# Layer-0 edges: a quarter of the outer product moved from VectorE to ScalarE

### What does this kernel compute?

```python
msg = jnp.concatenate([m0, m1.reshape(e, 96)], axis=-1)
agg = jax.ops.segment_sum(msg, row, num_segments=n)
a0 = agg[:, :64]                      # sums of scalar messages
xs = node_features[:, :64]            # scalar features of the node
...
u0 = jnp.einsum('nu,nv,uvw->nw', xs, a0, Wu_ss) * INV64 + ...
```

### What does the change do?

The first quarter of the outer product is no longer one VectorE multiplication with `a0` read from PSUM. It is 16 ScalarE copies of `a0` from SBUF, each of 64 columns and scaled by one column of `xs`, in four portions of four. They stand in ScalarE's step between the copies of halves 3 and 4, 4 and 5, 6 and 7, and between the root of the norm and half 8. TensorE's turns of halves 0 and 1 wait for the new piece, and one wait for the old piece goes.

```diff
+                    def columns(t, first):
+                        n, b = t.rows, t.slot
+                        if first == 0:
+                            act.wait_ge(q["a_out"], t.n + 1)
+                            if positive((t.n - 1) * HALVES + 2):
+                                act.wait_ge(q["half_turned"], (t.n - 1) * HALVES + 2)
+                        for u in range(first, first + 4):
+                            ins = nc.scalar.activation(outer_a[0:n, S * u:S * u + S], a0[0:n, b, :], ACT.Copy, scale=xs[0:n, b, u:u + 1])
+                        if first == 12:
+                            ins.then_inc(q["act_piece"], 1)
...
                             nc.scalar.copy(e.R[0:n, b, 0:S], psU[0:n, P:P + S]).then_inc(q["u0"], 1)
+                        if t4_:
+                            columns(t4_, 0)
                         if t5_:
                             half(t5_, 4)
+                        if t4_:
+                            columns(t4_, 4)
+                        if t5_:
                             half(t5_, 5)
...
                         if t5_:
-                            for h in range(6, 8):
-                                half(t5_, h)
+                            half(t5_, 6)
+                        if t4_:
+                            columns(t4_, 8)
+                        if t5_:
+                            half(t5_, 7)
                         t = tile(2)
                         if t:
                             norm.root(act, t)
+                        if t4_:
+                            columns(t4_, 12)
                         if t5_:
                             for h in range(8, HALVES):
                                 half(t5_, h)
...
                         if h < 2:
-                            pe.wait_ge(q["dve_piece"], t.n + 1)
-                            source = outer_d[0:n, :]
+                            pe.wait_ge(q["act_piece"], t.n + 1)
+                            source = outer_a[0:n, :]
...
                             pe.wait_ge(q["a_out"], t4_.n + 1)
-                            pe.wait_ge(q["dve_piece"], t4_.n + 1)
                             pe.sem_inc(pe_passed, 1)
...
-                        t4_ = tile(4)
-                        if t4_:
-                            n, b = t4_.rows, t4_.slot
-
-                            dve.wait_ge(q["a_out"], t4_.n + 1)
-
-                            if positive((t4_.n - 1) * HALVES + 2):
-                                dve.wait_ge(q["half_turned"], (t4_.n - 1) * HALVES + 2)
-                            nc.vector.tensor_tensor(outer_d[0:n, :].rearrange("p (u v) -> p u v", v=S), repeat(xs[0:n, b, 0:16], 2, S),
-                                                    repeat(psM[0:n, 2 * P:2 * P + S], 1, 16), ALU.mult).then_inc(q["dve_piece"], 1)
```

More of the change, by code:

```diff
@@ L1583, in layer0_edges @@
                 ak = sb("ak", [P, NB, 3, S])
-                outer_p, outer_d, outer_v = sb("outer_p", [P, PIECES, 1024]), sb("outer_d", [P, 1024]), sb("outer_v", [P, 3, 1024])
+                outer_p, outer_a, outer_v = sb("outer_p", [P, PIECES, 1024]), sb("outer_a", [P, 1024]), sb("outer_v", [P, 3, 1024])
                 OT = sb("OT", [P, 2, HALVES, 4, P])
@@ L1592, in layer0_edges @@
                     "zero_set", "zm_pool", "zm_act", "zm_turned", "c_turned", "zmt_out", "ct_out", "message", "a_out",
-                    "xa_turned", "xat_out", "laid", "maps", "products", "u1", "piece", "dve_piece", "vv_product", "vv_part", "vv_sum",
+                    "xa_turned", "xat_out", "laid", "maps", "products", "u1", "piece", "act_piece", "vv_product", "vv_part", "vv_sum",
                     "half_turned", "half_out", "used", "ut_out", "folded", "u0")}
@@ L1737, in step @@
                             if positive(t.n - (NB - 1)):
-                                act.wait_ge(q["dve_piece"], t.n - (NB - 1))
+                                act.wait_ge(q["act_piece"], t.n - (NB - 1))
                             if positive((t.n - (NB - 1)) * 3):
```

### What did one profiled run look like?

One profiled execution on the slowest core, in us unless ns is written; L12 is line 12 of the kernel. 1 busy time (PEld: TensorE's weight loads), 2 busy tenths in 40 slices (PEclk: granted clock), 3 DMA queues, 4 the chain that ended last, 5 costly groups with the idle time before them and its releaser, 6 DMA issues. The chain is left out here.

```text
span 5423.3 us, 117757 instructions
## 1 busy us (share of the span) xinstructions
PE 4064.8 (75%) x29310; PEld 3600.6 (66%) x29310; DVE 4347.9 (80%) x13650; ACT 2817.3 (52%) x8333; POOL 3229.1 (60%) x2946
## 2 busy tenths in 40 slices
PE   5676888888888888868878875666888477775767
PEld 4665777676777776756668764666787466665656
DVE  6887999999999999977777757999443387776998
ACT  5675555555555555539965535666322133334665
POOL 1112888888788888850048766666465477773322
PEclk8776888888888888979988875666677588887998
DMA  7997111111111111106643436777343223324555
GB/s 203 197 198 164 34 35 35 35 34 35 34 35 34 35 35 35 22 22 213 223 110 60 60 44 215 245 246 245 82 56 55 35 42 42 41 38 157 190 196 173
DMA packets 673464, 540.96 MB, mean 100 GB/s; under 512 B 357300, under 2 KB 527612, under 8 KB 672942
## 3 DMA queue, kind: packets, MB, share of 16 engines
q1 hardware_dynamic: 587166, 463.39, 30.5%
q0 software_dynamic: 86032, 73.97, 9.2%
HBM read 291.83 MB, written 245.21 MB: 99 GB/s over the span
## 5 line engine op out<-in xcount | busy, mean ns | idle before, releaser
L308 ACT ACTIVATE d_H<-d_X,d_shift,d_rstd 128x96 f32<-128x96 f32 (+2 forms) x2352 | 905.5, 464 | 535.2 <-DVE d_shift L303 533.5
L489 PE MATMUL d_psV<-K,d_H 128*96 128x128 f32 (+1 forms) x1568 | 310.9, 332 | 579.1 <-ACT d_H L308 576.9
L698 POOL DMA_INDIRECT e_X<-x,e_index x392 | 437.2, 1115 | 497.0 <-DMA e_index<-idx 357.6
L1677 ACT COPY e_OT<-e_psZ 128x512 f32<-128x512 f32 (+1 forms) x980 | 535.6, 583 | 245.1 <-PE e_psZ L1789 236.5
L1897 DVE TENSOR_TENSOR e_prod<-e_T,e_ak 128x2048 f32<-128x2048 f32 x294 | 654.4, 2281 | 4.7 <-issue 4.5
L1920 DVE TENSOR_REDUCE e_R<-e_prod 128x32 f32<-128x2048 f32 x294 | 653.2, 2278 | 0.0
L489 PEld LDWEIGHTS d_psV<-K,d_H 128*96 128x96 f32 (+1 forms) x1568 | 188.2, 148 | 662.8 <-ACT d_H L308 517.7
L1655 POOL TENSOR_TENSOR e_outer_v<-e_ak 128x1024 f32<-128x1024 f32 x294 | 608.0, 2470 | 0.7 <-PE e_psZ L1789 0.7
L1632 POOL TENSOR_TENSOR e_outer_p<-e_XA 128x1024 f32<-128x1024 f32 x294 | 570.6, 1969 | 7.5 <-PE e_psZ L1789 5.6
L249 DVE BATCH_NORM_STATS2 d_bn<-d_X 128x6 f32<-128x160 f32 (+1 forms) x1568 | 415.2, 313 | 137.2 <-DMA d_X<-x 69.4
L520 PE MATMUL d_psO<-W,d_HvT 96*128 96x96 f32 (+1 forms) x2352 | 461.0, 334 | 0.0
(11 more groups left out here) (232 smaller groups left out, 11756.1 us busy)
## 6 DMA issues: line engine op xcount, KB each, us to landing
d_X<-x SPq DMA_DIRECT2D x388, 320.0 KB, 3.1
x<-d_Y SPq DMA_DIRECT2D x194, 320.0 KB, 8.1
p<-d_Y SPq DMA_DIRECT2D x97, 384.0 KB
d_Pt<-p SPq DMA_DIRECT2D x97, 384.0 KB, 3.5
t<-e_zero SPq DMA_DIRECT2D x97, 320.0 KB
d_T<-t SPq DMA_DIRECT2D x97, 320.0 KB, 3.1
out<-d_Y SPq DMA_DIRECT2D x97, 320.0 KB
e_EQ<-same SPq DMA_DIRECT2D x388, 64.0 KB, 1.8
```

Source lines behind the costliest of these rows:

```text
L308: return nc.scalar.activation(out_ap, in_ap, ACT.Relu, bias=self.shift[0:n, b, q:q + 1], scale=self.rstd[0:n, b, q:q + 1])
L489: nc.tensor.transpose(psV[0:96, b % 2, q * n:(q + 1) * n], H[0:n, b, q // 2, at:at + 96], ident[0:n, 0:n])
L698: return pool.indirect_dma_start(out=out_ap, out_offset=None, in_=tab, in_offset=bass.IndirectOffsetOnAxis(ap=index, axis=0))
L1677: nc.scalar.copy(OT[:, t.slot % 2, h, :, 0:n], psZ[:, (h + 1) % 2, :].rearrange("p (c q) -> p c q", c=4)[:, :, 0:n]).then_inc(q["half_out" ...
```

### What were the times without the change?

| | |
|---|---|
| time, median of 3 (lowest to highest) | 5416.88 us (5410.95 to 5423.27) |
| the profiled execution, its own time | 5425.09 us |
| span of its trace | 5423.3 us |
| busy share of the span: TensorE matmul | 75% |
| TensorE weight load | 66% |
| VectorE | 80% |
| ScalarE | 52% |
| GpSimd | 60% |
| mean granted TensorE clock | 0.811 |

### What happened to the run time?

Run time went up by 8.8%.

| | before | after |
|---|---|---|
| time, median of 4 (lowest to highest) | 5420.08 us (5410.95 to 5423.65) | 5896.24 us (5884.10 to 5904.34) |
| ratio after to before | | 1.0876, 95% interval 1.0863 to 1.0889 |
| mean granted TensorE clock of the profiled execution | 0.811 | 0.767 |

The kernel became 476 us slower, where 200 us had been forecast. All of it lies in layer 0's edge stage: in the two profiled executions, from the first to the last reduction into `e_R` it was 1,873.5 us before (533.0 to 2,406.5) and is 2,350.5 us after (522.3 to 2,872.8), 477 us more.

What follows compares the result with a forecast made beforehand. The TensorE and ScalarE loop was to become the only bound: 17.5 + 3.8 = 21.3 us a tile, 2.0 over 19.3, 200 us over 98 tiles, VectorE's gain lost; 5,620 us, between 5,540 and 5,740, slower 0.90.

Steps and rivals of the forecast that it cites:

- TensorE and ScalarE form one loop, one after the other, and the copies land in it: Layer 0's edge stage: TensorE 9.2 us, then ScalarE 8.2 us nearly without gaps; all four portions stand behind U0T's copy.
- The rival: Portions fall into ScalarE's existing waits; VectorE's loop stays the bound, 1.2 us a tile shorter: 5,300 us; faster given 0.06.
- these 151.5 us: Layer 0's edge stage before: TensorE's wait for VectorE's sum outer_v before its last two turns, 1.8 us a tile.
- Sixteen copies cost 3.8 us: ScalarE's step: like copies of 64 columns start every 0.24 us, so sixteen scaled copies add 3.8 us.
- VectorE's gain, one product of 1.22 us a tile: VectorE's loop: the removed product alone worth up to 120 us over 98 tiles, lost behind the TensorE and ScalarE loop.
- The new step is 17.5 + 3.8 = 21.3 us: TensorE and ScalarE's loop becomes the only bound: 2.0 us over 19.3 a tile, 200 us over 98 tiles.
- may lose: After longer waits TensorE's eight first matmuls took 2.08 us, not 1.16; a step may lose one or two microseconds more.

### Why was the prediction right in direction and wrong in size?

**The main cause.** The sixteen scaled copies stand in the one stretch of a step in which ScalarE had no gap and TensorE waited for it. They lengthened that stretch, and the longer waits let TensorE's clock fall in nearly every step just as it began the part of the step that only TensorE can do. Per tile, between 700 and 2,300 us, the step went from 19.27 to 24.36 us: TensorE's part (first matmul of a tile to the copy of its update) from 9.21 to 12.14, 2.93 us, and ScalarE's part (from there to the next tile) from 10.06 to 12.23, 2.17 us. Over 98 tiles these are about 287 and 213 us, 500 together against 476 measured; the tiles outside this stretch were not taken apart.

**TensorE and ScalarE form one loop, one after the other, and the copies land in it: right.** With the copies added to the kernel before and VectorE's product kept, the kernel took 1.0861 times as long as before, as with the whole change (1.0876). With the copies moved up under TensorE's 80 matmuls it took 0.9933. The rival, that the copies fall into waits that ScalarE would have anyway, held in a part of the steps: before, ScalarE's part was 8.2 to 8.5 us in 41 of 82 steps, but 11.4 or more in 33. In the stretch read ScalarE waited 186.4 us for TensorE's turns, and these 151.5 us for VectorE's sum. In these steps the copies mostly took the place of a wait, so that the mean grew by 2.17 us and not by 3.5.

**Sixteen copies cost 3.8 us: nearly right.** Where ScalarE ran nearly without a wait, its part grew from 8.24 to 11.74 us, 3.5 us; four copies took 1.05 to 1.09 us.

**VectorE's gain, one product of 1.22 us a tile, is lost behind that loop: right.** The time saved became a wait: ahead of its reciprocal VectorE stood idle 0.5 us a tile before (41.5 us over 83) and 7.1 after (469.7 over 66), for ScalarE's square root of the norm. Even with the copies moved under the 80 matmuls the shorter VectorE loop was worth 0.7%, not the 2.2% that 1.22 us a tile over 98 tiles would make.

**The new step is 17.5 + 3.8 = 21.3 us: this is the step that failed.** The 17.5 us were TensorE's part and ScalarE's, 9.2 and 8.2 us, of one step of the timeline before, and the sum took TensorE's part as fixed at 9.2; measured, it was 12.14 and the step 24.36. The slower clock was named, as one or two microseconds that a step "may lose", and left out of the sum and the likeliest time. TensorE's part grew by 2.93 us a step on average, about 287 us over 98 tiles, which is the size of the miss (5,896 measured, 5,620 forecast). The clock as a term of its own is shown: with 28 idle transposes a step in TensorE's waits, and everything else as changed, the granted clock at the start of a tile was 1.00 instead of 0.50 in the steps read, TensorE's part fell from 12.14 to 8.25 us and the kernel took 1.030 times the time before instead of 1.0876. The price, though not that nearly every step would pay it, could have been read beforehand: in the kernel before, five of 82 steps had a TensorE part of 12.1 to 12.2 us, against 8.1 us in 33 of them.

**Which wait lowers the clock: not one alone.** With only the longest wait filled (2.7 us) TensorE's part stayed at 11.96 us; with only the two later places filled it was 8.35 us, though in the step read the clock had fallen in the longest one. So it counts at which point of the step the slow stretch lies; what decides the moment of the fall was not followed. The Trainium skill, "TensorE: Matmul & The Clock Gate", section "Loop structure matters more than you think", says that the loop nest determines whether matmuls stay warm. The trace agrees: TensorE's part took 12.14 or 8.25 us by what stood between the matmuls, and 12.14 or 9.43 by where the copies stood on another engine.

### What carries over to other kernels?

Idle share is no room: ScalarE was 52% busy, but the largest part of its idle time in the stretch read (351.8 us, 4.2 a tile) lay under TensorE's 80 matmuls, and the new work was placed after them; look at which engine waits for which at the very place. When a change lengthens TensorE's waits in each step, put the slow-clock duration of the matmuls that follow into the sum, taken from the slow steps that the trace already holds, and not into the range. Read a step at both clocks, and ask whether the slow stretch will fall on work that others wait for.

### What did the runs show of the hardware?

TensorE given useless work in its waits made the whole kernel faster than the change alone, 1.030 against 1.0876 times the time before. The mean granted clock of a stretch did not tell the time: 0.89 went with 19.27 us a step in the kernel before, with 18.84 with the copies moved up and with 21.12 with the two later waits of the change filled, and 0.97 with 21.16 with all three filled. In the change the clock fell although no single wait for ScalarE was over 2.7 us, and with that one filled also after waits of 0.97, 0.78 and 1.45 us.

About every sixth step, ScalarE's part was longer, 14.4 to 15.2 us in place of 11.7 after the change (10 of 65 steps), and TensorE stood idle 4.6 us on average with nothing to wait for ahead of the tile's first matmuls:

```profile
973.28 2.07 PE L1841 MATMUL e_psZ<-e_EQ,e_Zm 128*128 128x128 f32 x8 [4.59 <-issue]
```

The loop is unrolled over six tiles, so this is where it jumps back. With 28 more transposes a step on TensorE ScalarE's part of the long steps was 19.0 to 20.1 us, and the idle time 7.6 us (83.2 us over 11 times). It does not simply grow with the number of instructions: with 12 more transposes it was 3.8 us (41.9 over 11), with 16 more 4.7 (47.1 over 10), and in the kernel before 2.3 (27.4 over 12). The Trainium skill, "Runtime: NRT & Kernel Launch", section "Instruction fetch mechanics", says that a taken branch breaks the sequential fetch of instructions and can stall an engine. The place fits that; no run here takes the branch away.
